# Two quantisation scale chains rewritten with one VectorE operation fewer each

## The diff under test

The clip also multiplies by 1/127, so that the value kept is the quantisation step; its reciprocal is then the scale itself, the multiplication by 127 goes, and the later scales multiply by the weights' mean alone. In `quantize` and in the chain of each tile:

```diff
-dve.tensor_scalar(amax[:, h], amax[:, h], 1e-5, None, ALU.max).then_inc(a_clip.sem, 1)
-dve.wait_ge(a_clip.sem, a_clip.at(it, hf + 1))
-dve.reciprocal(qinv[:, h], amax[:, h]).then_inc(a_inv.sem, 1)
-dve.tensor_scalar(gate_scale[:, h], amax[:, h], w_mean[:, 0:1], 1.0 / 127, ALU.mult, ALU.mult)
-dve.tensor_scalar(up_scale[:, h], amax[:, h], w_mean[:, 1:2], 1.0 / 127, ALU.mult, ALU.mult
-                  ).then_inc(a_scales.sem, 1)
-dve.wait_ge(a_inv.sem, a_inv.at(it, hf + 1))
-dve.tensor_scalar(qscale[:, h], qinv[:, h], 127.0, None, ALU.mult).then_inc(a_scale.sem, 1)
+dve.tensor_scalar(amax[:, h], amax[:, h], 1e-5, 1.0 / 127, ALU.max, ALU.mult).then_inc(a_step.sem, 1)
+dve.wait_ge(a_step.sem, a_step.at(it, hf + 1))
+dve.reciprocal(qscale[:, h], amax[:, h]).then_inc(a_scale.sem, 1)
+dve.tensor_scalar(gate_scale[:, h], amax[:, h], w_mean[:, 0:1], None, ALU.mult)
+dve.tensor_scalar(up_scale[:, h], amax[:, h], w_mean[:, 1:2], None, ALU.mult).then_inc(a_scales.sem, 1)
 dve.wait_ge(a_scale.sem, a_scale.at(it, hf + 1))
...
-dve.tensor_scalar(hmax[:, one], hmax[:, one], 1e-5, None, ALU.max).then_inc(h_clip.sem, 1)
-dve.wait_ge(h_clip.sem, h_clip.at(it, t + 1))
-dve.reciprocal(hinv[:, one], hmax[:, one]).then_inc(h_inv.sem, 1)
-dve.tensor_scalar(down_scale[:, one], hmax[:, one], w_mean[:, 2:3], 1.0 / 127, ALU.mult, ALU.mult
-                  ).then_inc(h_down.sem, 1)
-dve.wait_ge(h_inv.sem, h_inv.at(it, t + 1))
-dve.tensor_scalar(hscale[:, one], hinv[:, one], 127.0, None, ALU.mult).then_inc(h_scale.sem, 1)
+dve.tensor_scalar(hmax[:, one], hmax[:, one], 1e-5, 1.0 / 127, ALU.max, ALU.mult).then_inc(h_step.sem, 1)
+dve.wait_ge(h_step.sem, h_step.at(it, t + 1))
+dve.reciprocal(hscale[:, one], hmax[:, one]).then_inc(h_scale.sem, 1)
+dve.tensor_scalar(down_scale[:, one], hmax[:, one], w_mean[:, 2:3], None, ALU.mult).then_inc(h_down.sem, 1)
 dve.wait_ge(h_scale.sem, h_scale.at(it, t + 1))
```

More of the change, by code:

```diff
@@ L229, in decoder @@
         amax = sb("amax", [P, T])
-        qinv = sb("qinv", [P, T])
         qscale = sb("qscale", [P, T])
@@ L239, in decoder @@
         hmax = sb("hmax", [P, T])
-        hinv = sb("hinv", [P, T])
         hscale = sb("hscale", [P, T])
@@ L358, in decoder @@
         xb_done, yx_done = signal("xb_done"), signal("yx_done", TS)
-        a_max, a_clip, a_inv, a_scales, a_scale, a_tmp, a_q = signal_rounds(
-            "a_steps", ("max", "clip", "inverse", "later scales", "scale", "rounding", "quantized"), TS)
+        a_max, a_step, a_scale, a_scales, a_tmp, a_q = signal_rounds(
+            "a_steps", ("max", "step", "scale", "later scales", "rounding", "quantized"), TS)
         aq_turned, aq_kept = signal("aq_turned", NB), signal("aq_kept", NB)
@@ L365, in decoder @@
         silu_done, hid_done = signal("silu_done", T), signal("hid_done", T)
-        h_max, h_clip, h_inv, h_down, h_scale, h_tmp = signal_rounds(
-            "h_steps", ("max", "clip", "inverse", "later scale", "scale", "rounding"), T)
+        h_max, h_step, h_scale, h_down, h_tmp = signal_rounds("h_steps", ("max", "step", "scale", "later scale", "rounding"), T)
         h_q = signal("h_q", T)
```

## The computation

```python
def _weight_quant(w):
    scale = 1.0 / jnp.clip(jnp.mean(jnp.abs(w)), 1e-05)
    wq = jnp.clip(jnp.round(w * scale), -1.0, 1.0) / scale
    return w + jax.lax.stop_gradient(wq - w)

def _act_quant(x):
    scale = 127.0 / jnp.clip(jnp.max(jnp.abs(x), axis=-1, keepdims=True), 1e-05)
    xq = jnp.clip(jnp.round(x * scale), -128.0, 127.0) / scale
    return x + jax.lax.stop_gradient(xq - x)

def _bitlinear(x, w):
    return jnp.einsum('bsi,oi->bso', _act_quant(x), _weight_quant(w))

gate = jax.nn.silu(_bitlinear(x, w_gate))
up = _bitlinear(x, w_up)
return _bitlinear(gate * up, w_down)
...
x = _layernorm(x + _L0_attn_ref(...))
x = _layernorm(x + _L0_xattn_ref(...))
x = _layernorm(x + _L0_ffn_ref(x, L0_ffn_w_gate, L0_ffn_w_up, L0_ffn_w_down), axis=-1)
# three more sublayers
```

## The kernel as it stood

| what | before |
| --- | --- |
| median of 3 runs (lowest to highest) | 1117.15 us (1117.03 to 1117.28) |
| the profiled execution, its own time | 1117.21 us |
| its span | 1115.5 us |
| mean granted TensorE clock | 0.995 of full speed |
| PE busy | 1031.1 us (92%) |
| DVE busy | 798.7 us (72%) |
| ACT busy | 636.3 us (57%) |
| POOL busy | 311.6 us (28%) |
| chain that ended last, by engine | PE 52%, DVE 27%, ACT 11%, issue 6%, POOL 3% |

### One profiled run, no edit

How to read it: one execution, slowest core, us unless ns; L and a number is a source line. 1 busy time by engine, 2 the same in 40 slices (tenths; PEclk the granted TensorE clock), 3 DMA queues, 4 the chain that set the end, 5 groups by cost and what they waited for, 6 DMA issues and landing times.

```text
span 1115.5 us, 19646 instructions
## 1 busy us (share of the span) xinstructions
PE 1031.1 (92%) x7176; PEld 676.5 (61%) x7184; DVE 798.7 (72%) x1880; ACT 636.3 (57%) x1728; POOL 311.6 (28%) x666
## 2 busy tenths in 40 slices
PE   9999899999899999999889999999889998898886
PEld 4577457855566655775547745775455665577463
DVE  3684886668697588648788588666869758864777
ACT  2582655385586357459468355647647724644833
POOL 1274102341065301142118420224105730224110
PEclk9999999999999999999999999999999999999999
DMA  9340000000010000000000000000000000000000
GB/s 342 87 150 1 20 10 1 1 1 2 1 39 1 20 2 9 1 1 1 1 20 20 1 20 1 10 1 1 1 1 20 2 1 1 1 1 1 2 1 20
DMA packets 16431, 22.78 MB, mean 20 GB/s; under 512 B 2256, under 2 KB 14032, under 8 KB 16208
## 3 DMA queue, kind: packets, MB, share of 16 engines
q1 hardware_dynamic: 15472, 20.85, 5.7%
q10 hardware_dynamic: 864, 0.68, 0.2%
HBM read 19.42 MB, written 2.10 MB: 19 GB/s over the span
## 4 chain that ended last, share of the span: by engine, by line
PE 52%; DVE 27%; ACT 11%; issue 6%; POOL 3%; DMA 1%; ACTq 0%; DVEq 0%; POOLq 0%
PE PS L534 8%; PE PS L941 4%; PE PS L706 4%; ACT work L1400 3%; PE PS L692 3%; PE PS L655 3%; ACT work L1626 3%; PE PS L910 2%; DVE stat L1764 2%; PE PS L565 2%; PE PS L672 2%; PE PS L801 2%; DVE maxx L1970 2%; PE PS L509 2%; DVE work L1975 2%
## 5 line engine op out<-in xcount | busy, mean ns | idle before, releaser
L2363 POOL TENSOR_TENSOR rstd<-var,minus_half 128x2 f32<-128x2 f32 x64 | 45.8, 716 | 528.1 <-DVE var L1777 528.1
L1626 ACT ACTIVATE work<-PS,nmax 120x256 f32<-120x256 f32 x256 | 118.5, 487 | 18.3 <-DVE nmax L2201 17.6
L2201 DVE TENSOR_REDUCE nmax<-PS 120x2 f32<-120x512 f32 x128 | 82.4, 686 | 36.0 <-PE PS L941 35.9
L1400 ACT ACTIVATE work<-PS,nmax 128x256 f32<-128x256 f32 x176 | 81.7, 487 | 16.3 <-DVE nmax L1837 16.1
L1837 DVE TENSOR_REDUCE nmax<-PS 128x2 f32<-128x512 f32 x128 | 82.4, 679 | 10.6 <-PE PS L655 10.6
L2377 POOL TENSOR_SCALAR work<-work,inv 128x256 f32<-128x256 f32 x176 | 81.6, 483 | 0.0
L2358 POOL TENSOR_TENSOR pool_pause<-minus_half 128x1 f32<-128x1 f32 x96 | 28.6, 298 | 179.3 <-DVE inv L1844 91.2
L655 PE MATMUL PS<-work 64*128 64x256 f32 x512 | 70.0, 397 | 5.9 <-ACT work L1400 5.6
L1353 ACT COPY turned_a<-PS 128x512 f32<-128x512 f32 x24 | 14.2, 590 | 99.7 <-PE PS L509 99.7
L655 PEld LDWEIGHTS PS<-work 64*128 64x128 f32 x512 | 44.6, 186 | 26.8 <-ACT work L1400 14.7
L706 PE MATMUL PS<-wo,work 128*128 128x256 f32 x256 | 58.5, 384 | 0.0
(11 more groups left out here) (276 smaller groups left out, 2536.3 us busy)
## 6 DMA issues: line engine op xcount, KB each, us to landing
xa<-in_x_dram SPq DMA_DIRECT2D x4, 512.0 KB, 4.0
out_dram<-x_room SPq DMA_DIRECT2D x7, 256.0 KB, 2.2
rows<-in_rows_dram SPq DMA_DIRECT2D x1, 1536.0 KB, 10.9
turned_x<-in_x_turned_dram SPq DMA_DIRECT2D x3, 512.0 KB, 3.6
late<-in_L_attn_W_dram SPq DMA_DIRECT2D x2, 768.0 KB, 8.3
wq<-in_attn_q_dram SPq DMA_DIRECT2D x1, 1024.0 KB, 9.8
wk<-in_attn_k_dram SPq DMA_DIRECT2D x1, 1024.0 KB, 11.8
late<-in_ffn_gate_dram SPq DMA_DIRECT2D x1, 1024.0 KB, 13.9
```

Source lines behind the costliest of these rows:

```text
L1400: op = act.activation(e0[u % 3][:, st, hh, :], bank(2 * (u % 2) + hh)[:, st * S:(st + 1) * S], ACT.Exp, bias=nmax0[:, u % 2, hh, st:st + 1 ...
L1626: op = act.activation(e1[:, par, r, kv, :], bank(SCORE_1[r])[0:M, kv * S:(kv + 1) * S], ACT.Exp, bias=nmax1[:, par, r, kv:kv + 1], accum_o ...
L2201: dve.tensor_reduce(nmax1[:, par, r, :], bank(SCORE_1[r])[0:M, :].rearrange("p (v s) -> p v s", v=2), AX.X, ALU.max, negate=True).then_inc ...
```

## A guess before measuring

VectorE's in-order chain was taken to bound the last pass, and the first three up to tile 1, then TensorE. Gains of 1.7 + 0.95 = 2.65 us gave 1114.5 us, range 1113.4 to 1116.2.

## Measured

About level: a run takes 0.31% less time than it did.

| what | before | after |
| --- | --- | --- |
| median (lowest to highest), 8 runs each | 1117.12 us (1117.01 to 1118.47) | 1113.59 us (1112.54 to 1114.85) |
| ratio of after to before | | 0.9969, 95% interval 0.9960 to 0.9978 |
| the profiled execution, its own time | 1117.21 us | 1113.65 us |
| its span | 1115.5 us | 1111.9 us |

The kernel is 3.5 us faster, between 2.5 and 4.5 us by the interval (0.0022 and 0.0040 of 1117.1 us). These lines are from the page of the kernel after: span, busy time, and the chain that ended last by engine.

A forecast was written before the change was run, and what follows sets the result against it.

The forecast's parts named there:

- One chain saves 0.19 us: In each VectorE chain, without the multiplication by 127, the rounding follows the later scale directly, 0.19 us earlier.
- the second operation in the clip costs nothing: In the chain's clip, the added second operation should cost no time.
- Not all 24 chains count: 24 times 0.19 would be 4.6 us; in the first three passes the chains of tiles 1 to 3 give nothing.
- In each of the first three passes TensorE follows by 0.57 us: Up to `up` of tile 2, three chains come 3 x 0.57 = 1.7 us earlier over the first three passes.
- 0.35 us that the prediction read as lost at that place: At `up` of tile 2, second pass, TensorE loses 0.35 us waiting for VectorE.
- some 0.3 us by estimate: Second pass: TensorE loses some 0.3 us more at the transposes and the `up` ahead of `up` of tile 2.
- In the last pass six chains save 1.14 us: Last pass: six chains would give 1.14 us; 0.95 us taken, as the down product of tile 1 arrives last.
- some 0.8 us: Last pass: the down product of tile 1 shifts by only some 0.8 us.
- Nothing outside the sublayer changes: After the changed sublayer nothing should take the gain back, as all engines start the next sublayer earlier together.
- A stretch at half clock: Strongest way to end slower: a TensorE gap, then about 5 us at half clock, about 1119.5 us; slower 0.03.

The follow-up runs named there:

- second comparison: The whole change run again, no edit to the changed kernel, beside the kernel before: 1113.09 us (5 runs) against 1116.62 us (21 runs), ratio 0.9965.

## Looking back

### Why the prediction held, and where its terms were off

The quantised sublayer has four tiles of 128 tokens in each of four passes, numbered 0 to 3. `gate` and `up` are TensorE's first two products of a tile, and the down product is the third. A chain is the row of small VectorE operations that makes a scale out of a largest value, once for each half of the tokens and once for each tile.

The main cause of the measured 3.5 us is that VectorE hands its quantised values over earlier at the places where TensorE had been waiting for them: 2.74 us of the 3.6 us by which the traces differ lie in the changed sublayer, 0.69, 0.62 and 0.62 us in the first three passes and 0.81 us in the last. The prediction was 1114.5 us, a gain of 2.65 us; the median came out at 1113.59 us. That 2.65 us stands so near the sublayer's 2.74 us is in part luck: the first three passes gave more than forecast (1.93 against 1.7 us) and the last less (0.81 against 0.95 us).

- One chain saves 0.19 us, and the second operation in the clip costs nothing. This held. The rounding starts about 0.2 us earlier in each of the 24 chains, and the clip's median is 154 ns with two operations against 153 ns with one. The Trainium skill ("VectorE: DVE Perf Modes", section "The TRN2 errata") says that a small VectorE instruction pays a fixed cost whatever its size; by that, one instruction fewer saves time where less work in an instruction does not. The trace agrees, with 0.15 us for the clip on 128x1 values and 0.17 us for the one on 128x2.
- Not all 24 chains count. This held and is the step that mattered. The chains of tiles 1 to 3 in the first three passes, 9 of 24, give next to nothing, because TensorE has the next pass's products to do without a gap from `up` of tile 2 to the down product. With these nine put back to the old form the kernel took 1112.56 us (whole change 1113.09 us on the same chip), and with only these nine in the new form 1116.62 us, the time of the kernel before. What they save shows as a longer wait of VectorE for the down product, 1.40 in place of 0.85 us. Only the first pass gained something by them, 0.08 us, as VectorE had been 0.05 us the later one there.
- In each of the first three passes TensorE follows by 0.57 us. It did, by 0.62 to 0.69 us: the two chains of `quantize` save 0.20 us each rather than 0.19 us. `up` of tile 2 starts 0.06 us after VectorE's hidden product of tile 1 ends, before the change and after it, and comes 0.60 us earlier in the pass. Of the 0.35 us that the prediction read as lost at that place, the change gives back 0.19 us, and 0.16 us are still lost; the other 0.41 us were regained ahead of `gate` of tile 2, where the prediction put some 0.3 us by estimate. With only the two chains of `quantize` new, each of these passes gained 0.4 us while the idle time ahead of `up` of tile 2 stayed at 0.20 us.
- In the last pass six chains save 1.14 us, of which 0.95 us counts, since the down product of tile 1 becomes the last to arrive. That the down product becomes the last was right, and the size too large: 0.81 us counted. The prediction let the down product shift by some 0.8 us, and it came only 0.63 us earlier in the pass. `up` of tile 2 waits for VectorE's hidden product of tile 1, ahead of which stand three chains (the two halves and tile 0), and from there to the down product TensorE takes 8.8 us before and after. The other 0.18 us is the distance by which VectorE had come behind the down product before the change. VectorE's own rounding of tile 3 came 1.17 us earlier, and what is over became waiting.
- Nothing outside the sublayer changes. This step missed. A gap of 0.26 us appeared on VectorE in the second pass ahead of its reciprocal, in both traces of the whole change and in that with the new form in the first three passes, and at this place in none of the others. Between the changed sublayers of the first and second pass these three kernels took 242.0 to 242.2 us, those that had neither the gap nor a stretch at half clock there 241.7 to 241.8 us. So some 0.3 us was given back. The 0.29 us that the kernel after lost ahead of the last pass's sublayer goes with its stretch near 799 us: that part took 240.0 to 240.2 us in the four traces with such a stretch and 239.7 to 239.9 us in three of the four without; the fourth, with only `quantize` new, took 240.2 us and had a gap of 0.24 us on VectorE there.
- A stretch at half clock was named only as a way to end slower, at a price of 5 us. The dearest stretch in eight traces cost 1.6 us (the part between the first two sublayers took 243.3 us in the kernel with the new form in the last pass only, where one fell near 285 us, against 241.7 us), and the one near 933 us cost nothing (the part before the last pass's sublayer took 239.7 us in that same kernel, with it, and 239.8 us in the kernel with only tiles 1 to 3 of the first three passes new, without it).
- In the result the stretches made a difference in the other direction. The traced run of the kernel before had one 84 us into the last part, which took 147.4 us; that of the kernel after had none there and took 145.8 us. In eight traces of all kernels the last part took 147.2 to 147.4 us in the three with that stretch and 145.7 to 145.8 us in the five without. It does not hang on the changed lines of the last pass alone: with the old form there and the new one in the first three passes it was absent, and with only `quantize` new in all passes it was present.
- Where the stretches fall may still hang on the change: the four traces of kernels in which both halves and tile 0 were new in the first three passes all had one near 799 us and none near 1052 us, and the other four had none near 799 us and three of them one near 1052 us. With one or two executions of each kernel that is no proof. The Trainium skill ("TensorE: Matmul & The Clock Gate", section "What's actually happening") says that one kernel can meet a different number of slow matmuls at its start from run to run. For the middle of a kernel no run here shows that: the two traces of the changed kernel have their stretches at the same places within 1 us. What these traces do show is that the same eight matmuls took 1.69 us before and 1.13 us after the change, behind the same 1.75 us of idle time.

The steps in the sublayer, less the 0.3 us of the gap, make 2.4 us; the medians differ by 3.5 us, both in the first comparison and in the second one. That remainder of 1.1 us is of the size of one stretch at half clock more or less, and that it is one is argued and not shown: the mean granted clock of an execution does not order the times (the kernel before took 1114.87 us at 0.995 of full speed and 1116.36 us at 0.997). The lowest times of the second comparison, 1114.87 us in 21 executions before and 1112.52 us in 5 after, are 2.35 us apart. The interval of 2.5 to 4.5 us is for the medians' whole difference. Why the kernel before met such stretches more often, if it did, no run here settles; the traces show one execution each.

### What to carry to other kernels

Before multiplying a saving by how often it occurs, ask at each place which engine arrives last at the next meeting point: here 9 of 24 nearly equal savings were worth next to nothing, since the engine that received them had other work queued. Where a saving counts, it counts up to the next engine's own limit: in the last pass 0.81 of 1.17 us. To size that limit, follow the other engine back to the instruction at which it last waited for the faster one, and count the savings ahead of it (three chains here, not six) and the distance by which the faster one had been the later (0.18 us here). And when a kernel is faster by a fifth of a per cent, cut both traces at the same instructions around the change, and look at the granted clock of every part, before all of the difference is credited to the change.

### What the runs showed of the hardware

The gap on VectorE: the first two rows are DVE in the kernel after, second pass, the next two the kernel before at the same place, the last two the kernel with tiles 1 to 3 of the first three passes in the old form.

```profile
410.02 0.17 DVE L1774 TENSOR_SCALAR var<-mv 128x2 f32<-128x2 f32 x1
410.45 1.76 DVE L1978 RECIPROCAL work<-PS 128x256 f32<-128x256 f32 x1 [0.26 <-issue]
```
```profile
410.55 0.17 DVE L1777 TENSOR_SCALAR var<-mv 128x2 f32<-128x2 f32 x1
410.64 1.76 DVE L1984 RECIPROCAL work<-PS 128x256 f32<-128x256 f32 x1
```
```profile
409.49 0.17 DVE L1782 TENSOR_SCALAR var<-mv 128x2 f32<-128x2 f32 x1
409.59 1.76 DVE L1996 RECIPROCAL work<-PS 128x256 f32<-128x256 f32 x1
```

The reciprocal starts 0.43 us after the instruction ahead of it in the first kernel and 0.09 to 0.10 us after it in the other two, and the profile names nothing that it waited for. The gap comes back at the same instruction in a repeated run of the same kernel, and is gone when tiles 1 to 3 of the first pass put three small instructions more ahead of it. A second gap of this kind stands in the kernel with only `quantize` new, in the sublayer behind the changed one, and in no other trace:

```profile
725.64 0.42 DVE L2107 SCALAR_TENSOR_TENSOR x_room<-work,PS 128x256 f32<-128x256 f32 x1 [0.24 <-issue]
```

What makes these gaps was not tested. The first costs as much as one and a half of the removed operations.
